# The state-space stage as one loop over 64 states, with the next batch's preparation inside it

## What was changed

The 64 states of the four batches become one loop. While batch `b` is scanned, PE, ACT and POOL prepare batch `b + 1` in fixed places of the loop, and DVE normalises batch `b + 2`. The convolution becomes four projections of shifted, padded input with the weights multiplied by the tap (`taps`), added up in PSUM. The product `du * B` is made by ACT in a layout with tokens on the partitions: eight activations of 128x256 with a scale by partition for each state, then PE transposes the result into PSUM (16 transposes for each state), and the scan reads it there. C is spread from float32 by a one-hot matrix. The products are added up by POOL in `y_sum`, which starts as `u * D_param` from ACT. ACT takes the positive part of delta; POOL makes delta and `du`. The diff is cut to the loops and the functions in which engines do new work.

```diff
 def pe_mamba(nc, k, pe, sm):
...
+    def convolve(q, c, g):
+        take_banks(g)
+        if c == 0 and g == 0:
+            pe.wait_ge(sm["xnT"], 2 * q + 2)
+            pe.wait_ge(sm["taps"], 1)
+        for tap in range(4):
+            mm = nc.tensor.matmul(k.ps[:, PREP + g, :], k.taps[:, tap, c * P:(c + 1) * P],
+                                  k.XNTp[:, tap + 512 * g:tap + 512 * g + 512], start=(tap == 0), stop=(tap == 3))
+        mm.then_inc(sm["conv_ps"], 1)
+        bank_reader[g] = ("conv", 4 * q + 2 * c + g + 1)
...
+    def input_to_tokens(q, r):
+        take_banks(0, 1)
+        pe.wait_ge(sm["du"], 2 * q + 2)
+        for t in range(4 * r, 4 * r + 4):
+            g = t % 4 // 2
+            for c in range(2):
+                mm = nc.tensor.transpose(k.ps[:, PREP + g, (t % 2) * 256 + c * P:(t % 2) * 256 + (c + 1) * P],
+                                         k.soft[:, c, t * P:(t + 1) * P], k.ident[:])
+            if t % 2 == 1:
+                mm.then_inc(sm["duT_ps"], 1)
+                bank_reader[g] = ("duT", 4 * q + 2 * r + g + 1)
...
+    def drive(N, c):
+        if c == 0:
+            pe.wait_ge(sm["scaled"], 2 * N + 2)
+        if N >= 1:
+            pe.wait_ge(sm["scan"], 2 * N - 1 + c)
+        for t in range(8):
+            mm = nc.tensor.transpose(k.ps[:, 2 * c + t // 4, (t % 4) * P:(t % 4 + 1) * P],
+                                     k.scaled[N % 2][t // 4][:, t % 4, c * P:(c + 1) * P], k.ident[:])
+        mm.then_inc(sm["drive"], 1)
+
+    def spread_c(N):
+        b, n = N // NSTATE, N % NSTATE
+        if n == 0:
+            pe.wait_ge(sm["low"], b + 1)
+        if N >= 1:
+            pe.wait_ge(sm["prod"], 2 * N)
+        for g in range(2):
+            mm = nc.tensor.matmul(k.ps[:, 4 + g, :], k.select[0:32, n * P:(n + 1) * P], half(k.low[b % 2][0:32, :], g),
+                                  start=True, stop=True)
+        mm.then_inc(sm["c_ps"], 1)
...
+    steps = state_steps(k)
+    for N, (b, n) in enumerate(steps):
+        q = b + 1
+        if N + 1 < len(steps):
+            drive(N + 1, 0)
+            drive(N + 1, 1)
+            spread_c(N + 1)
+        if n == 2 and b >= 1:
+            results(b - 1)
+        if q < k.B:
+            if n in (0, 1, 3, 4):
+                at = (0, 1, 3, 4).index(n)
+                convolve(q, at // 2, at % 2)
+            if n == 5:
+                low_rank(q)
+            if n == 6:
+                gate_input(q, 0)
+            if n in (7, 8):
+                delta(q, n - 7)
+            if n == 9:
+                gate_input(q, 1)
+            if n == 10:
+                rates_to_tokens(q)
+            if n in (12, 13):
+                input_to_tokens(q, n - 12)
+        if n == 15 and b + 2 < k.B:
+            tokens(b + 2)
+    results(k.B - 1)
...
 def act_mamba(nc, k, act, ch, sm):
...
+    def activate(q):
+        act.wait_ge(sm["conv"], 4 * q + 4)
+        nc.scalar.activation(k.u[:], k.u[:], ACT.Silu).then_inc(sm["u"], 1)
...
+    def take_gate(q, w):
+        act.wait_ge(sm["z_ps"], 2 * q + w + 1)
+        if q >= 2:
+            act.wait_ge(sm["y_ps"], 2 * (q - 1))
+        nc.scalar.activation(k.z[:, 2 * (q % 2) + w, :], both(k.ps[:, PREP:PREP + 2, :]), ACT.Silu).then_inc(sm["z"], 1)
+
+    def take_delta(q, c):
+        act.wait_ge(sm["delta_ps"], 2 * q + c + 1)
+        if q >= 1:
+            act.wait_ge(sm["duT_ps"], 4 * q)
+        nc.scalar.activation(k.soft[:, c, :], both(k.ps[:, PREP:PREP + 2, :]), ACT.Abs, bias=k.s_cols[:, 2 + c:3 + c])\
+            .then_inc(sm["abs"], 1)
+        nc.scalar.activation(k.delta[:, 2 * (q % 2) + c, :], both(k.ps[:, PREP:PREP + 2, :]), ACT.Relu,
+                             bias=k.s_cols[:, 2 + c:3 + c]).then_inc(sm["relu"], 1)
+
+    def soften(q):
+        act.wait_ge(sm["abs"], 2 * q + 2)
+        nc.scalar.activation(k.soft[:], k.soft[:], ACT.Exp, scale=-1.0).then_inc(sm["soft"], 1)
+        act.wait_ge(sm["soft"], 2 * q + 1)
+        nc.scalar.activation(k.soft[:], k.soft[:], ACT.Ln, bias=1.0).then_inc(sm["soft"], 1)
...
+    def decay(N):
+        b, n = N // NSTATE, N % NSTATE
         for c in range(2):
+            if n == 0:
+                act.wait_ge(sm["delta"], 2 * b + c + 1)
+            if N >= 2:
+                act.wait_ge(sm["scan"], N * 2 - 3 + c)
+            nc.scalar.activation(k.da[:, 2 * (n % 2) + c, :], k.delta[:, 2 * (b % 2) + c, :], ACT.Exp,
+                                 scale=k.A_neg[:, c, n:n + 1]).then_inc(sm["da"], 1)
+
+    def scale_input(N):
+        b, n = N // NSTATE, N % NSTATE
+        if n == 0:
+            act.wait_ge(sm["bT"], b + 1)
+            act.wait_ge(sm["duT"], 4 * b + 4)
+        if N >= 2:
+            act.wait_ge(sm["drive"], 2 * N - 2)
+        for t in range(8):
+            at = 8 * NSTATE * (b % 2) + t * NSTATE + n
+            ins = nc.scalar.activation(k.scaled[N % 2][t // 4][:, t % 4, :], k.duT[:, 8 * (b % 2) + t, :], ACT.Identity,
+                                       scale=k.bT[:, at:at + 1])
+            if t % 4 == 3:
+                ins.then_inc(sm["scaled"], 1)
...
+    steps = state_steps(k)
+    for N, (b, n) in enumerate(steps):
+        q = b + 1
+        decay(N)
+        if q < k.B and n in (14, 15):
+            take_input(q, n - 14)
+        if N + 1 < len(steps):
+            scale_input(N + 1)
+        if q < k.B:
+            if n == 1:
+                take_tokens(q)
+            if n in (2, 3, 5, 6):
+                at = (2, 3, 5, 6).index(n)
+                take_convolved(q, at // 2, at % 2)
+            if n == 6:
+                activate(q)
+            if n == 7:
+                take_low(q)
+                direct(q, 0)
+            if n == 8:
+                take_gate(q, 0)
+                direct(q, 1)
+            if n in (9, 10):
+                take_delta(q, n - 9)
+            if n == 10:
+                soften(q)
+            if n == 11:
+                take_gate(q, 1)
...
+def dve_mamba(nc, k, dve, ch, sm):
...
+    for piece in range(12):
+        norm_piece(0, piece)
+    dve.wait_ge(k.taps_loaded, 16)
+    nc.vector.tensor_tensor(k.taps[:], k.taps[:], k.WinT[:, 0:256].unsqueeze(1).to_broadcast([P, 4, 256]), ALU.mult)\
+        .then_inc(sm["taps"], 1)
+    norm_piece(0, 12)
+    for piece in range(13):
+        norm_piece(1, piece)
+    take_rates(0)
+    for N, (b, n) in enumerate(state_steps(k)):
         for c in range(2):
             dve.wait_ge(sm["da"], N * 2 + c + 1)
+            dve.wait_ge(sm["drive"], N * 2 + c + 1)
+            if N >= 2:
+                dve.wait_ge(sm["y_sum"], N * 2 - 3 + c)
+            nc.vector.tensor_tensor_scan(k.h[:, 2 * (n % 2) + c, :], k.da[:, 2 * (n % 2) + c, :], both(k.ps[:, 2 * c:2 * c + 2, :]),
+                                         0.0, ALU.mult, ALU.add).then_inc(sm["scan"], 1)
+        if n == 0 and b >= 1:
+            gate(b - 1)
+        if n == 3 and b >= 1:
+            add_results(b - 1)
+        if n == 12 and b + 1 < k.B:
+            take_rates(b + 1)
+        if 1 <= n <= 13 and b + 2 < k.B:
+            norm_piece(b + 2, n - 1)
         dve.wait_ge(sm["c_ps"], N + 1)
         for c in range(2):
             dve.wait_ge(sm["scan"], N * 2 + c + 1)
             h = k.h[:, 2 * (n % 2) + c, :]
+            nc.vector.tensor_tensor(h, h, both(k.ps[:, 4:6, :]), ALU.mult).then_inc(sm["prod"], 1)
+    gate(k.B - 1)
+    add_results(k.B - 1)
...
 def pool_mamba(nc, k, pool, sm):
+    def step_size(q, c):
+        pool.wait_ge(sm["soft"], 2 * q + 2)
+        pool.wait_ge(sm["relu"], 2 * q + c + 1)
+        delta = k.delta[:, 2 * (q % 2) + c, :]
+        nc.gpsimd.tensor_tensor(delta, delta, k.soft[:, c, :], ALU.add).then_inc(sm["delta"], 1)
+        pool.wait_ge(sm["delta"], 2 * q + c + 1)
+        pool.wait_ge(sm["u"], q + 1)
+        nc.gpsimd.tensor_tensor(k.soft[:, c, :], delta, k.u[:, c, :], ALU.mult).then_inc(sm["du"], 1)
+
+    nc.gpsimd.memset(k.XNTp[:, 0:3], 0.0).then_inc(sm["pad"], 1)
+    for b in range(2):
+        pool_norm_root(nc, k, pool, sm, b, 0)
+        pool_norm_root(nc, k, pool, sm, b, 1)
+    step_size(0, 0)
+    step_size(0, 1)
+    for N, (b, n) in enumerate(state_steps(k)):
+        for c in range(2):
+            pool.wait_ge(sm["prod"], 2 * N + c + 1)
             if n == 0:
+                pool.wait_ge(sm["ud"], 2 * b + c + 1)
             else:
+                pool.wait_ge(sm["y_sum"], 2 * N - 1 + c)
+            y = k.y_sum[:, 2 * (b % 2) + c, :]
+            nc.gpsimd.tensor_tensor(y, y, k.h[:, 2 * (n % 2) + c, :], ALU.add).then_inc(sm["y_sum"], 1)
+        if n in (3, 9) and b + 2 < k.B:
+            pool_norm_root(nc, k, pool, sm, b + 2, n // 9)
+        if n in (10, 11) and b + 1 < k.B:
+            step_size(b + 1, n - 10)
...
-        k.u, k.delta, k.du, k.b_row, k.soft = (arena.take([2, 1024]) for _ in range(5))
-        k.z, k.da = (arena.take([4, 1024]) for _ in range(2))
-        k.bc = arena.take([1024], BF16)
```

(207 more changed lines are left out.)

135 lines of the change are left out of this document (15 added, 120 removed).

## What the kernel has to compute

```python
xn = layernorm(x)
xs, z = split(xn @ W_in.T)                        # 256 channels each
u = silu(causal_conv(xs, conv_w, 4 taps) + conv_b)
dt_low, B, C = split(u @ W_xproj.T, [16, 32])     # 16, 16, 16
delta = softplus(dt_low @ W_dt.T + b_dt)
for each token t:                                 # state h: 256 channels x 16 states
    h = exp(delta[t] * A) * h + (delta[t] * u[t]) * B[t]
    y[t] = sum over the 16 states of h * C[t]
y = y + u * D_param
x = x + (y * silu(z)) @ W_out.T
```

## Baseline

| what | value |
|---|---|
| time, median of 3 runs (lowest to highest) | 3335.92 us (3333.4 to 3338.7) |
| profiled execution: its own time, span | 3340.34 us, 3338.6 us |
| state-space stage: first normalisation to last addition to x | 1900.5 to 2614.7 us of the span |
| in it, first scan starts, last product ends | 1954.7 us, 2603.5 us |
| the last batch: first scan starts | 2467.9 us |
| busy over the whole span: PE, DVE, ACT, POOL | 80%, 66%, 48%, 21% |
| from 2000 to 2050 us: busy PE, DVE, ACT, POOL | 31.76, 49.73, 18.58, 17.49 us of 50 |
| one table load on ACT in the stage | 1.28 us |

### Profiler output for the unedited kernel

The page is one execution under the profiler, slowest core; times in us unless marked ns, Lnnn a source line. Parts: engine busy times, 40 slices in busy tenths (PEclk is TensorE's granted clock), DMA queues, the critical chain, the costliest instruction groups (busy, mean ns, idle before and its releaser), DMA issues.

```text
span 3338.6 us, 53856 instructions
## 1 busy us (share of the span) xinstructions
PE 2682.9 (80%) x18688; PEld 1565.8 (47%) x18688; DVE 2205.2 (66%) x4845; ACT 1602.5 (48%) x2894; POOL 714.8 (21%) x918
## 2 busy tenths in 40 slices
PE   7998999899989986659868366667676888888888
PEld 4666666566656665625437222223232542323325
DVE  5664565456545645367863389999999787777745
ACT  4765566476736652312104153434353336666662
POOL 1000000000000006720127523222312212322220
PEclk9999999899989996879979678888887889999999
DMA  5000000000000001300003100000000260101000
GB/s 168 1 0 2 1 0 0 2 2 0 1 2 1 0 13 60 85 12 1 0 10 90 47 0 0 0 0 0 0 0 0 94 214 2 52 2 52 2 2 26
DMA packets 70399, 79.03 MB, mean 24 GB/s; under 512 B 9005, under 2 KB 47068, under 8 KB 70192
## 3 DMA queue, kind: packets, MB, share of 16 engines
q1 hardware_dynamic: 62000, 62.72, 5.8%
q0 software_dynamic: 8192, 13.67, 1.5%
HBM read 43.58 MB, written 35.52 MB: 24 GB/s over the span
## 4 chain that ended last, share of the span: by engine, by line
PE 22%; DVE 17%; issue 14%; POOL 8%; ACT 2%; POOLq 0%; DMA 0%; DVEq 0%; SPq 0%; ACTq 0%
DVE Wqkv L1953 5%; POOL arena L812 4%; PE ps L1829 3%; PE ps L962 3%; POOL slots_in L798 3%; PE ps L1121 3%; DVE W L1641 3%; DVE W L1627 2%; PE ps L1801 2%; PE ps L953 1%; DVE W L1636 1%; PE ps L1790 1%; PE ps L1130 1%; PE ps L1794 1%; DVE W L1581 1%
## 5 line engine op out<-in xcount | busy, mean ns | idle before, releaser
L432 DVE CUSTOM_DVE_ANT_0 arena<-ps,causal 128x512 f32<-128x512 f32 (+3 forms) x512 | 282.5, 589 | 327.4 <-PE ps L247 327.1
L356 ACT ACTIVATE arena<-ps 128x512 f32<-128x512 f32 (+1 forms) x640 | 334.3, 548 | 310.5 <-PE ps L260 309.2
L369 ACT ACTIVATE arena<-arena 128x640 f32<-128x640 f32 (+7 forms) x512 | 394.1, 770 | 36.2 <-DVE arena L432 32.7
L1953 DVE TENSOR_REDUCE Wqkv<-ps 128x2 f32<-128x1024 f32 (+3 forms) x384 | 353.1, 953 | 86.8 <-PE ps L1794 81.4
L260 PE MATMUL ps<-ident,arena 128*128 128x128 f32 x2304 | 345.9, 282 | 46.6 <-ACT arena L369 44.6
L1909 ACT ACTIVATE arena<-ps 128x1024 f32<-128x1024 f32 (+3 forms) x384 | 302.4, 809 | 162.5 <-PE ps L1801 158.8
L281 PE MATMUL ps<-arena,rope 128*64 128x128 f32 x4608 | 336.3, 281 | 0.0
L260 PEld LDWEIGHTS ps<-ident,arena 128*128 128x128 f32 x2304 | 250.0, 141 | 166.5 <-issue 142.9
L1636 DVE TENSOR_TENSOR_SCAN W<-arena,W 128x1024 f32<-128x1024 f32 x128 | 303.9, 2415 | 3.9
L1456 PE MATMUL ps<-W,ident 128*128 128x512 f32 x512 | 278.7, 695 | 0.0
L281 PEld LDWEIGHTS ps<-arena,rope 128*64 128x64 f32 x4608 | 243.6, 136 | 64.0 <-issue 53.2
(11 more groups left out here) (262 smaller groups left out, 4514.4 us busy)
## 6 DMA issues: line engine op xcount, KB each, us to landing
arena<-q_dram SPq DMA_DIRECT2D x4, 2048.0 KB, 9.6
arena<-k_dram SPq DMA_DIRECT2D x4, 2048.0 KB, 15.1
q_dram<-arena SPq DMA_DIRECT2D x24, 256.0 KB, 3.7
k_dram<-arena SPq DMA_DIRECT2D x24, 256.0 KB, 3.9
arena<-slots_in SPq DMA_DIRECT2D x8, 640.0 KB, 4.7
slots_out<-arena SPq DMA_DIRECT2D x8, 640.0 KB, 3.8
slots_in<-select SPq DMA_DIRECT2D x4, 640.0 KB, 6.3
X<-in_x_dram SPq DMA_DIRECT2D x4, 512.0 KB, 4.2
```

The source lines that it names most:

```text
L356: nc.scalar.activation(k.probT[:, n % 2, b0 * P:(b0 + nb) * P], k.ps[:, 4 + m % 2, 0:nb * P], ACT.Copy)\
L369: nc.scalar.activation(k.prob[:, i % 2, h, 0:w], k.prob[:, i % 2, h, 0:w], ACT.Exp, bias=k.neg_max[:, i % 2, h:h + 1], scale=-1.0, accum_o ...
L432: ins = nc.vector.tensor_tensor_reduce(k.prob[:, i % 2, h, 512 * g:512 * g + w], k.ps[:, banks[h], 0:w], k.causal[:, first:first + w], 1.0 ...
L1953: nc.vector.tensor_reduce(k.least[:, g, a, i % 4, c, :], k.ps[:, 2 * (m % 3):2 * (m % 3) + 2, 0:search_width(i, c)], AX_X, ALU.min)\
```

## Forecast, written ahead of the run

DVE bounded the stage before, and ACT was to be the new limit. Filling 69, batches 4 x 107, normalisation, gates and additions 30, loss behind ACT 60 and tail 10 made 597 us against 714: 3219 in all, predicted 3215 (3175 to 3275).

## Measured

The kernel now needs 3.1% less time.

| | before | after |
|---|---|---|
| time, median | 3336.52 us | 3235.46 us |
| lowest to highest | 3333.4 to 3338.7 us | 3233.05 to 3236.39 us |
| span of the profiled execution | 3338.6 us | 3234.0 us |
| from the start to the stage's first normalisation | 1900.5 us | 1891.1 us |
| the stage, to the last addition to x | 714.3 us | 617.7 us |

The ratio is 0.9693, 95% interval 0.9681 to 0.9706: 101 us faster. The stage gives 96.6 of the 104.6 us between the two profiles. Another 9.4 us go before the stage starts: the one-hot constants take POOL one selection of 2.00 us where they took three of 3.84 to 4.09 us. (In the chain that ended last, the page before gives the scan of line 1636 1% of the span, not the 3% named ahead; no reading here rests on it.)

What follows compares the result with a forecast made beforehand.

Steps and rivals of the forecast that it cites:

- A state needs 6.7 us of DVE, and ACT becomes the limit: State-space stage: two scans 4.4 us and two products 2.3 us make 6.7 us a state, 107 a batch; ACT limits.
- 30 us for normalisation, gates and additions: State-space stage, DVE: 30 us in the stage's sum, with about 12 us a batch named for normalisation, gate and addition.
- The scans are no longer stretched by POOL, because one operand lies in PSUM: Scans beside POOL: reading the second operand from PSUM, two take 4.4 us, against 5.69 us where POOL's product overlapped them.
- the strongest way to end slower: Each state: POOL's two 2.35 us additions stretch the new scans, 224 us lost, about 3440 us; slower had chance 0.07.
- ACT's scaled pieces cost 0.40 us back to back, and a state 5.5 us of ACT: Each state on ACT: two decays 2.2 us and eight pieces, likely 0.40 us each, at most 0.50: 5.5 us.
- 60 us are lost behind ACT's preparation and its table loads: States 6 to 12: PE waits in order for ACT's preparation, about 31 us a batch; 20 us lost in three batches.
- Filling 69 us, tail 10 us: Start and end of the state-space stage: filling takes 69 us, 53 before, and the tail 10 us.
- Nothing outside the stage: Rest of the kernel: no term; the stage's 117 us less was the whole gain, giving 3219 us in all.

Runs made afterwards that it cites:

- both reliefs: The kernel after, but for batches 1 to 3 without ACT's table loads and with PE doing one of four taps and one of eight tiles of B's projection: 3200.3 us.

## Afterwards

### Why the prediction was right, and which of its steps missed

The forecast was 3215 us (3175 to 3275); 3235.5 us were measured, 101 us faster where 121 were forecast.

**The main cause.** The kernel got faster because the pauses between the batches are gone. Three intervals of 40.7 us, each from the first scan of a batch's last state to the first scan of the next batch, became 6.6 us each: 102 us in all. The last batch, in which nothing is prepared, went from 135.6 to 112.0 us, mostly because DVE no longer makes the product `du * B`, 1.21 us in each of its 16 states. The filling, which is the stretch up to the first scan, took back 25 us, and 9 us were gained ahead of the stage. Two things together remove the pauses. The preparation left DVE, which had been busy for 101 of the 122 us of these intervals, and it now runs on the other engines beside the scans. With the preparation put back between the batches, but kept off DVE and with all the new work, the kernel took 3357.5 us, slower than before: leaving DVE is not enough. That the old preparation, left on DVE, could not have been hidden in the loop is argued and was not run: DVE idled only 2 us between the other states of the first three batches.

- **A state needs 6.7 us of DVE, and ACT becomes the limit: the first right, the second half right.** The prediction counted two scans of 4.4 us and two products of 2.3 us. In the last batch a state took 6.62 us. In the first three batches a state took 8.7 us as before: between their states DVE worked 331 us instead of 389, but waited 62 us instead of 2. No single engine was the limit there, as of 412.8 us PE was busy for 378, ACT for 352 and DVE for 351. A DVE product of 1.20 us put back in each state cost 43 us of its 77, and 62 us once ACT's table loads and most of PE's convolution and of B's projection had been taken away: DVE sets the pace, but not in all states.
- **30 us for normalisation, gates and additions: right as summed.** DVE spent 34 us on them between the first scan and the last product. The prediction also said 12 us a batch, which would make 48.
- **The scans are no longer stretched by POOL, because one operand lies in PSUM: right.** All 128 scans took 2.26 to 2.29 us, beside additions of POOL that cover most of them. With the second operand in SBUF and nothing else changed they took 3.92 us in the mean, and the kernel 3398.4 us in its one run, 163 us more. The prediction named this as the strongest way to end slower, with 224 us lost and 3440 us in all; it is real, and the change avoids it. The scans did take 211 us more, but DVE's waiting fell from 62 to 9 us in the first three batches. In the kernel before only 19 of the 128 scans were stretched, by 18 us in all, so this part of the gain is small. The Trainium skill, page "GPSIMD Engine Reference", section Specifications, says that the two engines share their SBUF interfaces, with contention for DVE instructions with two SBUF inputs; by that rule the two kernels should differ as they do, and the traces agree.
- **ACT's scaled pieces cost 0.40 us back to back, and a state 5.5 us of ACT: right.** Eight of them took 3.29 us (0.49 us each, overlapping), two decays 2.18 us. The row of the kernel before had shown only the 0.50 us of a single piece.
- **60 us are lost behind ACT's preparation and its table loads: the size right, the cause only in part.** DVE idled 62 us in the first three batches. The prediction let PE only wait for ACT and gave PE's own preparation no term. Yet a convolution piece of 6.55 us ahead of the transposes delays a scan by 4.66 us with ACT idle, and 14 of the 62 us lie ahead of the scans of state 5, where ACT has not yet loaded a table in that batch. Taking the 24 table loads away (eight a batch, seven were counted) saved 25 us of the 31 us that they take; taking three of four taps and seven of eight tiles of B's projection off PE, with all loads kept, saved 24 us; both together saved 35 us, and took 44 us of the 62 us of waiting. So the two engines largely lie on one chain, because each waits for the other's last copy or product in a fixed order. This is the step that failed, and that the size came out at 62 us with one of the two causes left out is in part luck.
- **Filling 69 us, tail 10 us: too short.** They took 79.5 and 13.4 us, which makes 14 of the 21 us by which the stage (617.7 us) exceeded its sum (597 us). The chain of the filling runs through PE too: a convolution piece every 3.44 us, four of them, before the first silu. The prediction didn't divide its 69 us, so which part of them was too short is not known.
- **Nothing outside the stage: wrong, to the good side.** The smaller one-hot matrix saved 9.4 us ahead of the stage, which by luck hid nearly half of the stage's 21 us.

What stays open: the 18 us of idle DVE time that remain in the first three batches with both reliefs were not traced to one engine, and no run put the y additions back on PE or moved the old DVE preparation into the loop.

### What to carry to other kernels

Work between two loops costs its whole chain of latencies, not its busy time: here, with the preparation off DVE, moving it into the loop paid 182 us and cost 59. That needs room in the loop: the engine that sets the pace must first be rid of the work. Price every engine's preparation, and see for each in-order engine what stands ahead of the operation that the pacing engine waits for; a piece longer than the slack becomes a gap, and two engines that wait for each other's copies share one chain, so relieving both can help less than the sum. Where POOL works beside DVE, keep one operand of the long DVE operations in PSUM.

### What the runs showed of the hardware that was not expected

- The contention on SBUF is mutual. In the kernel before, POOL's product always took 2.35 to 2.36 us and only the scan was stretched, two scans from 4.47 to 5.69 us. With the scan reading two SBUF tiles beside two additions, two scans took 7.82 us instead of 4.46 and two additions 6.65 us instead of 4.64.
- The same convolution piece of PE (four matmuls of 512 columns in float32, eight instructions in the profile) took 6.55 us at a granted clock of 0.55 and 3.70 us at 1.00, one state apart, after PE had been busy without a pause since 2002.8 us. The busy time of the stretches of PE's work at states 4, 5 and 11 (us, PE, weight loads, DVE, ACT, POOL, granted clock, DMA share, GB/s):

```profile
2006.50:2012.90 6.40, 6.40 (x10) 2.67 (x9) 2.87 (x3) 0.00 (x0) 6.05 (x3) 0.55 0.00 0
2016.60:2020.20 3.60, 3.60 (x10) 1.59 (x10) 3.57 (x6) 2.45 (x7) 0.00 (x0) 1.00 0.00 0
2071.60:2078.50 6.90, 6.85 (x33) 6.85 (x33) 3.69 (x6) 6.88 (x12) 4.84 (x3) 0.50 0.00 0
```

  The first stretch lies mostly at the lower of the two levels of 1.2 and 2.4 GHz, the second at the upper one. B's projection took 7.0 us at the lower level for 32 instructions with 16 result columns, with weight loads busy the whole time.
- A table load took 1.28 us with no idle time around it: ACT's piece ahead of it ended at 2069.26, the load began at 2069.28, and the gate's activation at 2070.57. The Trainium skill, page "ScalarE: Activation LUTs", section "What ACT_TABLE_LOAD costs", adds a drain of about 1380 ns to each switch of set; by it the 24 switches of the loop would cost an estimated 64 us, where the loads alone are 31 us and leaving them out saved 25. No such drain is seen here, and the trace decides.
